# The context's projections as ring pieces inside attention 1

### Which function is being tuned?

```
x = x + tanh(g_xattn[0]) * L0_xattn(layernorm(x), ctx)   # attention 1 (causal, self), then attention 2 (keys, values from ctx)
x = x + tanh(g_ffn[0])   * L0_ffn(layernorm(x))          # shared expert and top-1 of 8 experts on 512 picked rows
x = x + tanh(g_xattn[1]) * L1_xattn(layernorm(x), ctx, ctx)   # attention 3 (keys, values from ctx)
x = x + tanh(g_ffn[1])   * L1_ffn(layernorm(x))
...
K = einsum('bse,hed->bhsd', xk, Wk); V = ...; Q = ...    # 16 heads of 16
att = softmax(scores / sqrt(...)); out = att @ V; out @ Wo + bo
```

### What was edited?

Pass C is removed from the stage ahead of attention 1. Its work becomes pieces of attention 1's ring: C_t turns a context chunk, C_k makes half of one projected key, C_v half of one projected value. ScalarE takes C_t and C_v out of the ring and the high part of C_k; VectorE takes the rest of C_k, GpSimd its low part. A piece stands every 2.6 steps, from the first step of the second unit on. The context is loaded a chunk at a time into a smaller buffer. The 23 later weights are issued singly, one every 0.7 steps from step 20 on. The keys, queries and values of the first group are loaded chunk by chunk while pass A runs, the last chunk's behind the first unit's maxima. The index arithmetic of VectorE, which stood after the first chunk, is spread over later chunks of pass A. The biases come in one load and are split by ScalarE and GpSimd; the bias of v3 is added by a TensorE matmul. Loads of later groups are issued block by block.

```diff
+APART = 0.9
+C_PACE = 2.6
...
+            at = float(self.start[1])
+            for c in range(NC):
+                pieces = [("C_t", c, 0), ("C_t", c, 1)]
+                for w in range(2):
+                    pieces += [("C_k", c, w, 0), ("C_k", c, w, 1)] + [("C_v", c, w, half) for half in range(2 if c < NC - 1 else 1)]
+                for piece in pieces:
+                    self.where[int(at)][2].append(piece)
+                    if piece[0] == "C_v":
+                        self.sp.append((int(at) + 1.6, "cv", piece[1:]))
+                    elif piece[0] == "C_k" and piece[3] == 1:
+                        self.sp.append((int(at) + 5.1, "ck", piece[1:3]))
+                    elif piece == ("C_t", c, 1) and c < NC - 1:
+                        self.sp.append((int(at) + 1.7, "ctx", c + 1))
+                    at += C_PACE
+            self.sp.append((-0.995, "first", NC - 1))
+            self.sp.append((-0.5, "weights", None))
+            self.sp += [(20 + 0.7 * k, "later", k) for k in range(23)]
...
+            def load_first(c):
+                for w in range(2):
+                    sp.wait_ge(parts_out[w], START + 48 * (c + 1))
+                sp.wait_ge(v_out, START + 16 * (c + 1))
+                at = slice(c * CH, c * CH + CH)
+                for blk in range(6):
+                    for stack, name, of in ((stackK, "k1", K_PARTS), (stackQ, "q1", Q_PARTS)):
+                        sp.dma_start(stack[0][D * blk:D * blk + D, :, at],
+                                     scr_qk[name][of[blk], 0:64, at].rearrange("(h d) q -> d h q", d=D))\
+                          .then_inc(sem(f"first_in_{c}"), 16)
+                sp.dma_start(vg[0].rearrange("p k h d -> p k (h d)")[:, R * c:R * c + R, :],
+                             scr_v["v1"][at, 0:128].rearrange("(k p) n -> p k n", p=P)).then_inc(sem(f"first_in_{c}"), 16)
...
-            for c in range(NC):
-                i = NC + c
-                project(i, wt["wk2"], 2, 2 * i - 1)
-                project(i, wt["wk3"], 4, 2 * i)
-                if c < NC - 1:
-                    turn_x(i + 1)
-                project_v(i, wt["wv2"], NC + 2 * c)
-                project_v(i, wt["wv3"], NC + 2 * c + 1)
-            pe.wait_ge(sem("later_in"), START + W_LATER)
...
+            def c_k(ring, c, w, oc):
+                empty(pe, ring, ("C_t", c, 1))
+                b = enter(ring, ("C_k", c, w, oc))
+                n = tiles_in(c) * P
+                for cc in range(2):
+                    mm = pe.matmul(ps[:, b, 0:n], wt[f"wk{w + 2}"][:, cc, oc * P:(oc + 1) * P], xT[:, cc, 0:n],
+                                   start=(cc == 0), stop=(cc == 1))
+                mm.then_inc(sem("ring_full_1"), 1)
...
-            load_kv(1, 0)
-            load_q(1, 0)
-            pass_c()
...
-                pass_c(c)
...
+            pass_a(1)
+            read_index()
+            pass_a(2)
+            for r in range(R):
+                first_entry(r)
+            pass_a(3)
+            rows_to_move()
+
+            def rest_k(ring, c, w, oc):
+                b = full(dve, ring, ("C_k", c, w, oc))
...
-            dve.wait_ge(sem("later_in"), START + W_LATER)
-            dve.wait_ge(sem("tanh_done"), START + 1)
             attend(1)
```

More of the change, by code:

```diff
@@ L155, in __init__ @@
         self.order = self.head + [i for w in self.where for slot in w for i in slot] + self.tail
-        self.ring = Ring(str(run), [i for i in self.order if i[0] not in self.NO_ENTRY], (), (4, 5, 6))
+        self.ring = Ring(str(run), [i for i in self.order if i[0] not in self.NO_ENTRY], ("C_t", "C_v"), (4, 5, 6))
     def lay(self, run):
@@ L213, in lay @@
                 at = min(t for t in self.turned.values() if t >= at) + 0.3
-            self.sp.append((at, "kv", (a, i % NG)))
+            at = max(at, 1.5)
+            self.sp += [(at + APART * blk, "kv", (a, i % NG, blk)) for blk in range(7)]
             if a != 2 or i % NG:
-                self.sp.append((max([at] + [t for t, kind, _ in self.sp if a == 2 and kind == "q2"]) + 0.2, "q", (a, i % NG)))
+                at = max([at + APART * 6] + [t for t, kind, _ in self.sp if a == 2 and kind == "q2"])
+                self.sp += [(at + APART * (blk + 1), "q", (a, i % NG, blk)) for blk in range(6)]
         if run == 1:
@@ L219, in lay @@
             turns = sorted(t for t in self.turned.values() if t >= free)
-            self.sp += [(turns[0] + 0.3, "moe", None), (turns[1] + 0.3, "kv", (3, 0))]
+            self.sp += [(turns[0] + 0.3, "moe", None)] + [(turns[1] + 0.3 + APART * blk, "kv", (3, 0, blk)) for blk in range(7)]
         self.sp.sort(key=lambda e: e[0])
@@ L454, in build @@
         parts = [[region(at + 512 * n, (2, CH), BF16) for n in range(3)] for at in (18432, 6144)]
-        vst = [region(at, (R, H, 32)) for at in (20480, 24576, 20480)]
+        vst = region(20480, (R, H, 32))
+        vst_c = w1[:, 0:2 * H * 32].rearrange("p (r h d) -> p r h d", h=H, d=32)
+        c_parts = [region(20480 + 512 * n, (2, CH), BF16) for n in range(3)]
+        bias_raw = arena[0:1, 14336:14336 + len(bias_names) * E]
+        bias_low = [arena[0:1, at:at + len(bias_names) * E // 2].bitcast(BF16) for at in (12288, 13312)]
+        c_rest = z2[:, :, :].rearrange("p r e -> p (r e)").rearrange("p (o q) -> p o q", q=CH)
         XT = (xT, accS)
@@ L609, in _, with load_ctx_weights, move_biases @@
             sp.dma_start(idx_i[:, :, M:M + R], A["index_col"]).then_inc(sem("index_in"), 16)
-            for c in range(NC):
[L611 to L615, removed]
+            assert len(weights_later) == 23
+            def load_ctx_weights():
+                load_ctx(0)
+                for dst, src in weights_ctx:
+                    sp.dma_start(dst, src).then_inc(weights_c, 16)
+            def move_biases():
+                sp.wait_ge(sem("bias_part"), START + 3)
+                for part in range(2):
+                    sp.dma_start(bias3[1 + part:2 + part, :, :].rearrange("p n e -> p (n e)"), bias_low[part])\
+                      .then_inc(sem("bias_made"), 16)
+            sp.wait_ge(sem("staging"), START + N_STAGING)
+            for half in range(2):
+                sp.dma_start(stackK[half][QROWS:QROWS + 3, :, :].rearrange("p h (b k) -> p (h b) k", k=P),
+                             ones[:, :].unsqueeze(1).to_broadcast([3, 4 * S // P, P])).then_inc(sem("ones_made"), 16)
             def store_parts(p, c, k, name, chunk=None):
@@ new lines, in store_v, with store_ck @@
+            def store_v(c):
+                sp.wait_ge(v_staged, START + c + 1)
+                sp.dma_start(rows_of_v(0, c * CH, CH), vst.rearrange("p r h d -> p r (h d)")).then_inc(v_out, 16)
+            def store_ck(c, w):
+                n = 2 * c + w
+                dst = [scr_qk[f"k{w + 2}"][i, :, c * CH:(c + 1) * CH].rearrange("(o p) q -> p o q", p=P) for i in range(3)]
+                for part, (done, v) in enumerate((("c_hi", 2 * n + 2), ("c_mid", n + 1), ("c_lo", n + 1))):
+                    sp.wait_ge(sem(done), START + v)
+                    sp.dma_start(dst[part], c_parts[part]).then_inc(sem("ck_out"), 16)
@@ new lines, in store_cv @@
+            def store_cv(c, w, half):
+                empty(sp, PLANS[1].ring, ("C_v", c, w, half))
+                for h in range(half, 2 if c == NC - 1 else half + 1):
+                    sp.dma_start(rows_of_v(w + 1, c * CH + 2 * P * h, 2 * P), vst_c.rearrange("p r h d -> p r (h d)"))\
+                      .then_inc(sem("cv_out"), 16)
+            def load_first(c):
[10 more added lines that the diff above has]
+                             scr_v["v1"][at, 0:128].rearrange("(k p) n -> p k n", p=P)).then_inc(sem(f"first_in_{c}"), 16)
@@ L644, in load_kv @@
                     sp.wait_ge(sem("acc_out_1"), START + NC * (gi - 1))
-                for blk in range(6):
+                if (a, g) == (2, 0):
+                    sp.wait_ge(sem("ck_out"), START + 48 * 2 * NC)
+                    sp.wait_ge(sem("cv_out"), START + 16 * 4 * NC)
+                if blk < 6:
                     sp.dma_start(stackK[half][D * blk:D * blk + D, :, :],
@@ L648, in load_kv, with load_q @@
                                  .rearrange("(h d) q -> d h q", d=D)).then_inc(sem(f"kv_in_{half}"), 16)
[L649 to L658, removed]
+                else:
+                    sp.dma_start(vg[half].rearrange("p k h d -> p k (h d)"),
+                                 scr_v[f"v{a}"][:, g * 128:g * 128 + 128].rearrange("(k p) n -> p k n", p=P))\
+                      .then_inc(sem(f"kv_in_{half}"), 16)
+            def load_q(a, g, blk, at=0, n=S, done=None):
+                done = done or f"q_in_{g % 2}"
+                sp.dma_start(stackQ[g % 2][D * blk:D * blk + D, :, at:at + n],
+                             scr_qk[f"q{a}"][Q_PARTS[blk], g * 64:g * 64 + 64, at:at + n]
+                             .rearrange("(h d) q -> d h q", d=D)).then_inc(sem(done), 16)
             def move_maxima(run, u):
@@ L683, in move_q @@
```

(183 more changed lines are left out.)

177 lines of the change are left out of this document (81 added, 96 removed).

### Where does the old version spend its time?

One profiled execution on the slowest core, in us unless ns is written; L12 is line 12 of the kernel. 1 busy time (PEld: TensorE's weight loads), 2 busy tenths in 40 slices (PEclk: granted clock), 3 DMA queues, 4 the chain that ended last, 5 costly groups with the idle time before them and its releaser, 6 DMA issues.

```text
span 2325.1 us, 33438 instructions
## 1 busy us (share of the span) xinstructions
PE 2156.8 (93%) x11786; PEld 821.7 (35%) x11786; DVE 1745.8 (75%) x3313; ACT 1210.6 (52%) x1353; POOL 304.8 (13%) x467
## 2 busy tenths in 40 slices
PE   4859999999989999999999889589999999999998
PEld 2532333333333333333333345323333333333365
DVE  6459888887677998898887557588888888886221
ACT  1323566665544666666664443116666666666411
POOL 2431114212222000000000013210000000002000
PEclk8977999999999999999999999869999999999999
DMA  7885031403004205014001303225005022000000
GB/s 210 193 264 74 2 55 21 67 10 47 22 26 78 33 2 74 1 19 57 2 2 73 59 25 109 81 74 68 2 1 74 1 32 44 28 16 2 1 18 18
DMA packets 96975, 115.37 MB, mean 50 GB/s; under 512 B 11872, under 2 KB 80371, under 8 KB 96435
## 3 DMA queue, kind: packets, MB, share of 16 engines
q1 hardware_dynamic: 95730, 110.37, 23.2%
q0 software_dynamic: 1088, 2.89, 0.5%
HBM read 70.43 MB, written 43.06 MB: 49 GB/s over the span
## 4 chain that ended last, share of the span: by engine, by line
PE 80%; DVE 13%; issue 2%; DMA 2%; ACT 1%; SPq 1%; POOL 1%; DVEq 0%; POOLq 0%; ACTq 0%
PE ps L1379 22%; PE ps L1357 20%; PE ps L1419 18%; DVE mxb L1810 8%; PE ps L1290 4%; PE ps L1539 4%; PE ps L1548 2%; PE ps L1297 1%; PE ps L1239 1%; PE ps L1486 1%; PE ps L1389 1%; PE ps L1280 1%; PE ps L1247 1%; DMA scr_v<-arena 1%; PE ps L1291 1%
## 5 line engine op out<-in xcount | busy, mean ns | idle before, releaser
L1810 DVE TENSOR_REDUCE mxb<-ps 128x1 f32<-128x512 f32 (+4 forms) x2304 | 1356.6, 647 | 141.2 <-PE ps L1357 117.0
L1077 ACT ACTIVATE arena<-ps 128x1024 f32<-128x1024 f32 (+4 forms) x1152 | 1076.9, 985 | 702.8 <-PE ps L1419 701.1
L1357 PE MATMUL ps<-arena 96*128 96x512 bf16 (+2 forms) x2688 | 778.1, 347 | 42.7 <-DVE mxb L1810 28.2
L1419 PE MATMUL ps<-arena 99*128 99x512 bf16 (+3 forms) x2304 | 645.7, 374 | 8.0 <-DMA arena<-scr_m 7.1
L1379 PE MATMUL ps<-arena 128*32 128x512 f32 (+4 forms) x4608 | 599.4, 592 | 2.9 <-POOL arena L922 1.7
L1357 PEld LDWEIGHTS ps<-arena 96*128 96x128 bf16 x2688 | 216.8, 98 | 643.5 <-issue 519.2
L1419 PEld LDWEIGHTS ps<-arena 99*128 99x128 bf16 (+1 forms) x2304 | 213.7, 99 | 245.2 <-ACT arena L1077 33.9
L860 POOL CAST mparts<-mneg 16x128 bf16<-16x128 f32 x48 | 13.4, 279 | 1165.0 <-DVE mneg L1824 1155.0
L1379 PEld LDWEIGHTS ps<-arena 128*32 128x32 f32 (+1 forms) x4608 | 91.1, 108 | 200.0 <-issue 172.1
L829 POOL TENSOR_TENSOR rs<-ve,mhalf 128x4 f32<-128x4 f32 (+1 forms) x34 | 35.2, 1035 | 433.3 <-DVE ve L1719 267.6
L1539 PE MATMUL ps<-xT,arena 128*128 128x512 f32 x192 | 83.2, 593 | 0.0
(11 more groups left out here) (222 smaller groups left out, 1309.2 us busy)
## 6 DMA issues: line engine op xcount, KB each, us to landing
arena<-scr_k SPq DMA_DIRECT2D x72, 256.0 KB, 8.8
arena<-scr_q SPq DMA_DIRECT2D x60, 256.0 KB, 13.2
scr_v<-arena SPq DMA_DIRECT2D x12, 1024.0 KB, 5.6
arena<-scr_v SPq DMA_DIRECT2D x12, 1024.0 KB, 17.9
scr_k<-arena SPq DMA_DIRECT2D x36, 256.0 KB, 3.2
scr_q<-arena SPq DMA_DIRECT2D x36, 256.0 KB, 2.3
arena<-scr_q SPq DMA_DIRECT2D x48, 64.0 KB, 2.4
scr_m<-mparts SPq DMA_DIRECT2D x144, 4.0 KB, 1.4
```

Of the source, the lines that this page charges most:

```text
L1077: act.activation(probs[2 * (s % 2) + pair][0:kn, :, c0:CH], ps[0:kn, 2 * pair:2 * pair + 2, c0:CH], ACT.Exp, scale=scales[plan.units[u][0] ...
L1357: mm = pe.matmul(ps[:, b, at:at + n], sq[0:QROWS, j, q0:q0 + P], sk[0:QROWS, j, kb * CH:kb * CH + n], start=True, stop=not masked)
L1419: mm = pe.matmul(ps[0:kn, j, c0:CH], sk[0:QROWS + 3, j, kt * P:kt * P + kn], sq[0:QROWS + 3, j, qc * CH + c0:qc * CH + CH], start=True, st ...
L1810: dve.tensor_reduce(dst, ps[:, b, 0:nj * n].rearrange("p (j n) -> p j n", j=nj), AX.X, ALU.max).then_inc(ring_free, 1)
```

### How fast was the old version?

| what | value |
|---|---|
| median of three runs | 2324.06 us (2323.35 to 2325.08) |
| profiled execution, own time | 2327.15 us |
| its span | 2325.1 us |
| TensorE matmul busy | 2156.8 us (93%) |
| VectorE busy | 1745.8 us (75%) |
| ScalarE busy | 1210.6 us (52%) |
| GpSimd busy | 304.8 us (13%) |
| chain that ended last | TensorE 80%, VectorE 13%, DMA 2% |

### What happened to the run time?

Run time stayed within half a per cent, up by 0.15%.

| | before | after |
|---|---|---|
| median of 20 runs each, same chip | 2326.01 us (2321.88 to 2332.23) | 2329.66 us (2327.42 to 2333.22) |
| ratio to before | 1 | 1.0015 (95% interval 1.0008 to 1.0021) |
| profiled execution: span | 2325.1 us | 2326.4 us |
| first score tile | 163.05 us | 82.14 us |
| first matmul of probabilities times v | 188.25 us | 111.45 us |

The kernel became slower by 0.15%, where 1.1% faster was forecast. The early start came as planned, and within twelve units all of it was gone. In TensorE's timeline of the kernel after, the columns are start, duration, line, operation, tiles and count; the bracket is idle time before the row and what ended it. These rows answer.

What follows compares the result with a forecast made beforehand. It took attention 1 as filled by TensorE, so moved work lengthens it: 2324 - 78 (early start) + 48 (moved work) - 4 (idle filled) + 8 (stalls) = 2298 us, range 2282 to 2314 us.

Steps and rivals of the forecast that it cites:

- The early start: Before attention 1, removing the projection stage puts the first score tile at about 85 us, a gain of 78 us.
- The price of the moved work: In attention 1, 3.25 chunks at 14.75 us of TensorE make 48 us, nearly all of which lengthens that stretch.
- the sum: Whole kernel: 2324 - 78 + 48 - 4 + 8 = 2298 us.
- Stalls: In attention 1, 8 us: the first piece waits for context and weights, and 38 pieces compete for three ring banks.
- idle time to be filled: In attention 1, perhaps 4 us of the moved 48 us fall into TensorE's present idle time.
- The rival: In attention 1, ScalarE frees banks behind an exponential: 38 us of stalls, 2336 us; slower by over 0.2% had chance 0.08.

### Why was the prediction wrong?

**Main cause.** The change moved work from a stage where TensorE was busy 50.7 of 79.6 us into attention 1, which TensorE already fills. There the context's projections lengthened the end by 78.6 us: with the pieces left out and everything else of the change kept, the kernel took 2251.0 us, with them 2329.7 us. That is as much as the removed stage had taken. Of it 65.2 us are more busy time of TensorE and 13.9 us more idle time in the first three head groups of attention 1.

**The early start: right in size, in part by luck.** The first tile was put at about 85 us and the gain at 78 us, from the end of the last x projection in the kernel before (83.5 us) and 2 us for VectorE's remaining work. That projection now ended at 78.4 us, and VectorE was done only at 86.6 us; the two misses nearly cancel. The first tile was issued at 82.14 us, the tiles flowed from 86.91 us, and the first probabilities-times-v matmul came 76.8 us earlier than before; without the pieces 75.1 us of it reached the end.

**The price of the moved work: too low, the step that failed.** It was taken as 14.75 us for a full chunk, from starts inside the removed stage's long runs of equal matmuls, 48 us in all. In attention 1 TensorE was busy 65.2 us more. That this price counts one to one was the right idea: with half of the key and value matmuls gone, TensorE's rows lost 21.9 us and the kernel 21.2 us. Of the 17 us that were missing, 8 are in the pieces themselves, which cover 56.1 us: keys 24.4 us where 22.3 were forecast, values 23.9 where 22.8, turning 3.4 where 2.8, and the value's new bias matmuls 4.5 us, which the sum left out. The other 9 us are longer times of attention's own matmuls. In them is a lowered clock of 0.74 from 280 to 300 us, worth 0.26 x 20 = 5.2 us; but the kernel without pieces lost some 3.5 us in the same way elsewhere, so it explains only a part. This split was read and not tried part by part, and the rest stays open.

**Stalls: too low.** 8 us of stalls less 4 us of idle time to be filled were allowed, 4 us net; the pieces cost 13.9 us of idle time. 7.0 us of TensorE's waits stand behind banks that held a key piece: VectorE takes the remainder only after ScalarE has taken the high part, and waited 13.0 + 11.5 us for that. 3.2 us stand behind banks that held a value piece, and 2.4 us behind GpSimd's causal cut. A second buffer for the stored values and key parts took 5.1 us off the kernel. The wait for the key remainders was read from the trace only.

**The rival: wrong in kind, near in size.** As the strongest way to a slower kernel the forecast put another 1 us of stall on each of the 38 pieces, giving 2336 us. The idle time came to 13.9 / 38 = 0.37 us a piece; the rest of the miss was TensorE's own time. That 2336 us lies near the measured 2329.7 us is luck.

**The sum again.** The forecast expected 78 us from the early start and 52 us given back, a gain of 26 us. Without the pieces the gain was 75.1 us; the pieces gave back 65.2 + 13.9 = 79.1 us in the stretch, 78.6 us at the end. A ceiling was there to be read: at most 29 us could be won, TensorE's idle time in the removed stage, and the forecast took nearly all of it. Work dearer by 65.2 - 50.7 = 14.5 us than in that stage, together with 13.9 us of waits, consumed 28.4 us of it, and some 4 us lost ahead of the first maxima did the rest. The Trainium skill ("Perfetto Trace Analysis", Optimization Strategy) says that where the most-contended engine changes over time, interleaving those regimes may help. This case's trace shows the limit: TensorE was busy 64% (50.72 of 79.60 us) in the one regime and 96% (351.06 of 364.38 us) in the other, and interleaving them brought nothing. Whether another spacing of the pieces than one every 2.6 steps would save part of the waits was not tried.

### What carries over to other kernels?

When work is moved from a stage of its own into a stage that its engine already fills, the most to be won is that engine's idle time in the removed stage, not the stage's length; read that first (here 29 of 80 us). Then price the work as it will run, in short pieces among other matmuls, with every hand-over that frees its bank and every store that waits its turn in another queue's order: here the dearer work and the waits took 28 of the 29 us. A kernel without the moved pieces, and one with half of their matmuls, separate the worth of the earlier start from the price of the pieces in two runs.

### What did the runs show of the hardware that was not expected?

Tiny VectorE instructions lasted as long as GpSimd's large ones beside them. In the kernel after, VectorE and then GpSimd around the first tile (start, duration, line, operation):

```profile
82.95 2.04 DVE L1795 TENSOR_TENSOR first_code<-first_code,code 128x4 f32<-128x4 f32 x1
85.03 0.86 DVE L1796 TENSOR_SCALAR sc<-first_code 128x4 f32<-128x4 f32 x1
85.92 0.16 DVE L1797 SCALAR_TENSOR_TENSOR sc<-first_code,sc 128x4 f32<-128x4 f32 x1
```

```profile
80.30 4.67 POOL L903 TENSOR_TENSOR arena<-arena 128x1024 bf16<-128x1024 f32 x2 [11.32 <-ACT arena L1094]
84.92 0.95 POOL L920 MEMSET w<- 128x1024 f32 x1
```

Four elements a row took 2.04 and 0.86 us, ending at 84.99 and 85.89 us, just as GpSimd's subtraction (84.97) and memset (85.87) ended; the next instruction of the same size took 0.16 us. VectorE's first maxima stand behind these instructions, so the delay is most of the 4.25 us that TensorE waited before 86.91 us; this was read from the rows and not tried. Before the change, the copy of a value chunk took 4.40 us beside a 6.92 us memset of GpSimd, and 0.69 us without it. The Trainium skill ("SBUF — State Buffer", SBUF: two separate sides) says that GpSimd and some VectorE instructions (in a mode that uses both ports, or with two inputs in SBUF against a GpSimd instruction that reads it) share a pair of ports, and that whichever starts first holds it for the whole instruction. These rows agree with it, and no run here takes GpSimd's work away to show it.

TensorE's clock, at one of two levels (1.2 and 2.4 GHz), fell within attention 1 without a long wait ahead of it. It was granted in full (1.00) from 260 to 280 us, where TensorE was busy 18.90 of 20 us, and had a mean of 0.74 from 280 to 300 us. The same eight matmuls at this place, first in the kernel after, then in the one with second buffers, where the clock stayed at 1.00:

```profile
281.60 1.51 PE L1502 MATMUL ps<-arena 128*32 128x384 f32 x8 [1.67 <-POOL arena L980]
```

```profile
281.35 0.85 PE L1514 MATMUL ps<-arena 128*32 128x384 f32 x8 [1.66 <-POOL arena L991]
```

They took 1.51 and 0.85 us behind idle times of 1.67 and 1.66 us. So this idle time alone does not decide it, and the longer wait of the kernel after, 2.31 us for a value bank, came only later, before 290.97 us. The pieces are not needed for it either: without them the mean clock was 0.88 from 390 to 400 us and 0.84 from 500 to 510 us. What lowers the clock at these places stays open.
